# A mask product with its squares: who sets the ones column, who squares groups 0 to 3, and a wait told apart

### Which function is being tuned?

```python
mask = (x > 0).astype(emb_w.dtype)          # x: 1024 x 20000 int32
ev = mask @ emb_w                           # 20000 x 16
sum_sq = mask @ jnp.sum(emb_w * emb_w, axis=1)
second = 0.5 * (jnp.sum(ev * ev, axis=-1) - sum_sq)
y = g_bias + mask @ bias_w + second[:, None]
```

### What does the change do?

GpSimd's program is taken out, and VectorE writes the ones column as its first instruction. Ahead of the reduction of groups 0 to 3 VectorE has one more wait, on the transfer of the second slice, for which it has waited once already. ScalarE gets a program: a square of one element, early, and then half the squares of groups 0 to 3, as soon as their sums are there. VectorE squares groups 4 to 7 alone, and its last reduction waits for both.

```diff
+        table_in = sb("table_in", [1, 1], fp32)
...
+        s_square = sem("s_square")
...
-        def gpsimd_program(pool):
-            nc.gpsimd.memset(ones[:, :], 1.0).then_inc(s_ones, 1)
-
...
+            nc.vector.memset(ones[:, :], 1.0).then_inc(s_ones, 1)
             dve.wait_ge(s_w, 16)
...
             for n, (g0, g1) in ((0, (0, 4)), (2, (4, GROUPS))):
                 dve.wait_ge(s_acc, n + 1)
+                if n == 0:
+                    dve.wait_ge(s_slice[1], 16)
                 nc.vector.tensor_reduce(sums[:, g0:g1, :], parts[:, g0:g1, :, :], AX_X,
                                         ALU.add).then_inc(s_fin, 1)
 
             dve.wait_ge(s_fin, 2)
-            ev = sums[:, :, 0:DIM]
+            ev = sums[:, 4:GROUPS, 0:DIM]
             nc.vector.scalar_tensor_tensor(ev, ev, 0.5, ev, ALU.mult, ALU.mult).then_inc(s_fin, 1)
             dve.wait_ge(s_fin, 3)
+            dve.wait_ge(s_square, 2)
             nc.vector.tensor_reduce(y[:, :], sums[:, :, :], AX_X, ALU.add).then_inc(s_y, 1)
+
+        def scalar_program(act):
+            square = mybir.ActivationFunctionType.Square
+            act.wait_ge(s_ones, 1)
+            nc.scalar.activation(table_in[:, :], ones[0:1, 0:1], square).then_inc(s_square, 1)
+            ev = sums[:, 0:4, 0:DIM]
+            act.wait_ge(s_fin, 1)
+            nc.scalar.activation(ev, ev, square, scale=math.sqrt(0.5)).then_inc(s_square, 1)
...
-        gpsimd_program(nc.gpsimd)
         vector_program(nc.vector)
         tensor_program(nc.tensor)
+        scalar_program(nc.scalar)
```

More of the change, by code:

```diff
@@ L1 @@
+import math
 from contextlib import ExitStack
```

### What did one profiled run look like?

How to read it: one execution, slowest core, us unless ns; L and a number is a source line. 1 busy time by engine, 2 the same in 40 slices (tenths; PEclk the granted TensorE clock), 3 DMA queues, 4 the chain that set the end, 5 groups by cost and what they waited for, 6 DMA issues and landing times.

```text
span 199.3 us, 3214 instructions
## 1 busy us (share of the span) xinstructions
PE 68.9 (35%) x1264; PEld 58.2 (29%) x1264; DVE 108.9 (55%) x93; POOL 0.4 (0%) x5
## 2 busy tenths in 40 slices
PE   0000137304720571057007700760175017427374
PEld 0000025203610451056005500650164016426263
DVE  0699479208900990098019702960395049458696
POOL 0000000000000000000000000000000000000000
DMA  6999999999999999999999999999999999989992
GB/s 222 475 421 421 474 434 460 421 447 474 447 421 421 421 421 421 421 421 421 421 421 447 474 447 421 447 474 447 421 421 421 421 403 403 483 375 447 405 391 67
DMA packets 2592, 83.30 MB, mean 418 GB/s; under 512 B 416, under 2 KB 672, under 8 KB 928
## 3 DMA queue, kind: packets, MB, share of 16 engines
q1 hardware_dynamic: 2592, 83.30, 97.2%
HBM read 83.30 MB, written 0.00 MB: 418 GB/s over the span
## 4 chain that ended last, share of the span: by engine, by line
DMA 76%; DVE 11%; PE 6%; issue 3%; DVEq 2%; SPq 1%
DMA x_ring<-x_all 76%; DVE masks L127 10%; PE acc L185 6%; SPq L104 1%; DVEq L127 1%; DVEq L146 1%; DVEq L143 0%; SPq L108 0%; SPq L95 0%; DVE sums L172 0%; SPq L91 0%; DVE mask_last L166 0%; DVE sums L177 0%; DVE y L179 0%
## 5 line engine op out<-in xcount | busy, mean ns | idle before, releaser
L127 DVE TENSOR_SCALAR masks<-x_ring 128x2048 bf16 (+1 forms) x78 | 91.5, 1217 | 81.8 <-DMA x_ring<-x_all 80.5
L185 PE MATMUL acc<-weights,masks 128*128 (+1 forms) x1240 | 67.6, 222 | 105.7 <-DVE masks L127 105.7
L185 PEld LDWEIGHTS acc<-weights,masks 128*128 128x128 bf16 x1240 | 57.2, 120 | 116.1 <-issue 115.8
L196 PE MATMUL acc<-weights,ones 1*128 1x51 bf16 x8 | 0.5, 216 | 22.0 <-DVE weights L138 22.0
L196 PEld LDWEIGHTS acc<-weights,ones 1*128 1x128 bf16 x8 | 0.4, 112 | 22.0 <-DVE weights L138 22.0
L131 DVE TENSOR_TENSOR left<-raw 128x2528 f32<-128x2528 f32 x1 | 2.8, 2793 | 6.7 <-DMA raw<-w_all 6.7
L138 DVE TENSOR_TENSOR weights<-left,weights 128x2686 bf16<-128x2686 f32 x1 | 3.0, 2958 | 0.0
L136 DVE TENSOR_TENSOR left<-raw,weights 128x2686 f32<-128x2686 f32 x1 | 3.0, 2957 | 0.0
L132 DVE TENSOR_REDUCE emb_sq<-left 128x158 f32<-128x2528 f32 x1 | 2.8, 2786 | 0.0
L137 DVE CAST weights<-left 128x2686 bf16<-128x2686 f32 x1 | 1.6, 1564 | 0.0
L135 DVE CAST weights<-raw 128x2686 bf16<-128x2686 f32 x1 | 1.6, 1560 | 0.0
(11 more groups left out here) (4 smaller groups left out, 0.4 us busy)
## 6 DMA issues: line engine op xcount, KB each, us to landing
x_ring<-x_all SPq DMA_DIRECT2D x1, 6272.0 KB, 24.2
x_ring<-x_all SPq DMA_DIRECT2D x1, 4096.0 KB, 14.6
x_ring<-x_all SPq DMA_DIRECT2D x1, 2048.0 KB, 19.1
raw<-w_all SPq DMA_DIRECT2D x1, 1343.0 KB, 5.9
x_ring<-x_all SPq DMA_DIRECT2D x1, 1024.0 KB, 21.1
x_ring<-x_all SPq DMA_DIRECT2D x1, 512.0 KB, 21.9
x_ring<-x_all SPq DMA_DIRECT2D x1, 256.0 KB, 22.1
x_ring<-x_all SPq DMA_DIRECT2D x1, 192.0 KB, 22.1
```

What stands on the lines that cost most here:

```text
L127: return nc.vector.tensor_scalar(masks[m][:, cols], x, 0.0, None, ALU.is_gt)
L185: last = nc.tensor.matmul(acc[:, j, 0:PARTS * COLS], mask[:, j * P:(j + 1) * P], w, start=False, stop=stop)
L196: nc.tensor.matmul(acc[:, j, 0:PARTS * COLS], ones[:, :], weights[0:1, TILES + 1, :, :].rearrange("p k c -> p (k c)"), start=True, stop=Fa ...
```

### How long did it take before?

| | |
|---|---|
| median time (lowest to highest of 3) | 200.67 us (200.67 to 200.84) |
| time of the profiled execution | 200.71 us |
| its span in the trace | 199.3 us |
| share of the span in which the 16 DMA engines were busy | 97.2% |
| mean DMA rate over the span | 418 GB/s |
| VectorE busy | 108.9 us (55%) |
| TensorE busy, products | 68.9 us (35%) |
| GpSimd busy | 0.4 us, 5 instructions |
| ScalarE | no instruction |

### What did the forecast say?

The prediction took the kernel as bound by its input, with DMA engines busy 97.2% of the span; 0.07 us saved less 0.03 us for waits left 0.04 us, giving 200.63 us, range 200.35 to 200.95 us.

### Faster or slower?

New time over old: 1.0013, so close to no change.

| | before | after |
|---|---|---|
| median time (22 runs each) | 200.77 us | 201.08 us |
| ratio, with its 95% interval | | 1.0013 (1.0007 to 1.0019) |
| time of the profiled execution | 200.71 us | 200.83 us |
| its span | 199.3 us | 199.5 us |

The change makes the kernel slower, by 0.26 us (0.14 to 0.38) by the ratio. That is within 0.2%, as was thought likeliest, but the other way, and outside the range of 200.35 to 200.95 us.

What follows compares the result with a forecast made beforehand.

Steps and rivals of the forecast that it cites:

- thought likeliest: Whole kernel: a time within 0.2% of the kernel before, chance 0.81; faster by over 0.2% had 0.09, slower 0.10.
- the start has slack: Start: VectorE idles until 6.69 us, so a memset of about 0.2 us and ScalarE's first square with setup cost nothing.
- VectorE's square gets shorter by about 0.07 us: End chain: VectorE squares 64 fewer elements per partition at an estimated 1.1 ns each, saving about 0.07 us of 0.30 us.
- two more waits cost 0.03 us: On the chain: two more waits counted as 0.03 us, from the 0.02 us steps seen between its links.
- ScalarE's square is off the path: Tail: input ready at 196.72 us, VectorE's square ending near 197.40 us, so ScalarE has almost 0.7 us.
- The way to slower that was named: Tail: ScalarE's setup or a square over 0.7 us delays the last reduction; half a microsecond of waiting gives 201.2 us.
- the change does not touch the transfers: Whole span: transfers and masks stay as they were, so the change acts only at the start and in the last microseconds.
- The sum: End chain up to the last reduction: 0.07 us saved less 0.03 us for waits, leaving 0.04 us gained.
- the sign: Whole kernel: the change was forecast to make it faster, by 0.04 us.

### Why was the prediction wrong?

The main cause of the measured outcome: the change moves an 8 KB packet of program code, which the trace shows under the instruction queue and whose place follows VectorE's program, onto the store of the result. The packet comes 0.63 us after VectorE's last reduction, 0.24 us ahead of the store's packets; one of the store's 16 landings (the signals that its parts have arrived) then comes 0.48 us after the other fifteen, and the last one comes 1.98 us after the reduction, where it came at 1.44 us before. With three waits more at VectorE's start, on a semaphore long met, the changed kernel did all the same work, its packet fell into the idle time between the input and the store, the store landed at 1.47 us, and it took 200.60 us, a ratio of 0.9991 (0.9980 to 1.0001) to the kernel before, against 1.0013 (1.0007 to 1.0019) for the change itself.

Point by point:

- That the start has slack held. ScalarE's table load (1.28 us) and VectorE's memset (0.17 us) were done by 2.0 us, and the weights landed at 6.60 us.
- That VectorE's square gets shorter by about 0.07 us held: 0.24 us instead of 0.30 in the chain.
- That two more waits cost 0.03 us was too much: between the square and the last reduction 0.02 us pass, before and after, and from the start of the last mask to the end of the last reduction it is 1.50 us instead of 1.57, shorter by the whole 0.07 us of the square. No run prices the wait on the second slice by itself.
- That ScalarE's square is off the path held: it ran from 196.57 to 196.83 us, and VectorE's square began at 196.95 us. The way to slower that was named, ScalarE late in the tail, did not happen. With ScalarE's program taken out of the change, the packet and a store that lands at 1.95 us stayed; with ScalarE's part alone added to the kernel before, it took 200.53 us, a ratio of 0.9980 (0.9971 to 0.9989).
- The step that failed is "the change does not touch the transfers". It touches no transfer that the program issues, but the instructions that it adds to VectorE moved a transfer that the program does not issue. The sum ended with the last reduction, and so it took the store's 1.4 us as fixed; it became 2.0 us, +0.54 us by the landings.
- A second term was missing, of the other sign. Before, the packet came behind the end of the span, and over 68 runs an execution took 1.57 us more than its span; in every other kernel it took 1.30 to 1.32 us. That gives back 0.26 us. With five waits more at its start and nothing else, the kernel before had its packet ahead of the store, took 1.31 us more than its span, and became faster, to a ratio of 0.9989 (0.9980 to 0.9998): 0.22 us (0.04 to 0.40), which holds the 0.26 us.
- The level was off by a further 0.10 us that has nothing to do with the change: the forecast stood on three runs of the kernel before, at 200.67 us, and 22 runs gave 200.77 us. The ratio of 1.0013 on 200.67 us would have been 200.93 us, still in the range; the sign would have been missed all the same.

The sum with both terms: 0.54 lost at the store, less 0.07 for the square, less 0.26 behind the span, makes 0.21 us slower; measured were 0.26 us (0.14 to 0.38). The spans alone agree as well: 199.33 us on average in 33 runs of the kernel before and 199.81 us in 11 of the changed one on the same chip, 0.48 us more, where 0.54 less 0.07 is 0.47. For ScalarE's part alone it is 0.07 and 0.26 gained, 0.03 lost at the store, so 0.30 us faster than the kernel before; measured were 0.40 us (0.22 to 0.58). For the change with three waits more the sum is the same 0.30 us; measured were 0.18 us (from 0.40 faster to 0.02 slower).

The Trainium skill, in "Runtime: NRT & Kernel Launch", section "Instruction fetch mechanics", says that an engine's sequencer fetches the next block of its program through a DMA queue of its own while it executes the current one, and calls crossing a block's boundary mostly hidden. The trace agrees as far as a queue apart from the kernel's transfers goes: the packets stand under "q14 instruction". Whether the cost is hidden depends here on the place: four of the kernels had the packet elsewhere in the tail or among the inputs with the store at its 1.4 us, and the changed kernel paid 0.5 us. The same section of the Trainium skill gives blocks of 16 KiB. Each of the nine traces has one packet of that queue from the span's start on, of 8 KB, and here the measured size holds.

What stays open:

- Why the packet comes where it does. VectorE's program alone moves it (with five waits more in the kernel before, from 2.80 us behind the reduction to 1.88 us before its end), but two programs that are both three instructions longer than before had it at +0.63 and at -1.88 us, so length alone does not tell. In the one two of the three instructions stand among the last ones, in the other all three stand at the start; no run changes the place of an instruction alone.
- How the packet delays the landing. In the four traces with a late store the late landing came 1.35 us after the packet's start, and in three of them nine of the store's 144 packets, a sixteenth, started only when the packet had ended. That fits one of 16 DMA engines which carried the packet first and its part of the store behind it, but the records do not name the engine.
- The change with 48 waits more, with its packet 22.7 us ahead of the end and the store at 1.47 us, took 200.89 us (1.0005, 0.9996 to 1.0014), where the sum gives 0.30 us less than the kernel before; its median span was 199.6 us, and that of the change with three waits more 199.3 us. The packet among the input transfers does not explain its trace: the last input transfer on the chain that ended last began at 173.95 us, 0.26 us later than with three waits more, and the packet came only at 175.40 us. What cost the 0.26 us before that is not shown.
- The change with ScalarE's early square alone took 0.26 us more than the kernel before (0.08 to 0.44), where the sum from its one trace gives 0.45 us (0.71 lost at the store, 0.26 given back). That trace is of the slowest of its 11 runs.

### What carries over to other kernels?

When a change alters how many instructions an engine has, look for the instruction queue's packets in the DMA view of the last microseconds, and at the us to landing of the last store: they are part of the sum, though no line of the kernel issues them. Compare also the time less the span, over all runs and not in the one profiled execution. A result of a few tenths of a microsecond at the end may be the place of such a packet and not the work that was changed; a few met waits in an idle stretch move the packet, and a run with them, with its trace read for where the packet went, tells the two apart before a good change is thrown away.

### What did the runs show that was not expected?

- One 8 KB packet of program code just ahead of a 4 KB store made it land 0.5 to 0.7 us later (four traces, packet at 0.60 to 0.80 us after the reduction, late landing 1.35 us after the packet's start in each); at +1.30 us or at -0.33 us it cost at most 0.03 us.
- Five waits that were long met made the kernel before faster, 200.60 us against 200.82 us, ratio 0.9989 (0.9980 to 0.9998). The changed kernel took 200.60 us with three such waits and 200.89 us with 48 of them (24 instructions by the count of the program).
- The time outside the span is not a constant: it was 1.57 us on average with the packet behind the span (68 runs), and 1.30 to 1.32 us in the runs of the kernels that had the packet earlier.
